# Where the fourth norm's residual is made, and seven smaller moves: a three-layer kernel on one core

## The chip, the cores and the metric

The kernel runs on one core of a Trainium2 chip. The core has a matrix engine (TensorE, PE in the profile), a vector engine (VectorE, DVE), an activation engine (ScalarE, ACT), a general engine (GpSimd, POOL), an engine that only issues transfers (SyncE, SP), and 16 DMA engines. Each engine runs its own list of instructions in order; an instruction can wait for semaphores that others raise. The metric is the device time of one execution in microseconds (us).

## The reference

The input x has 16 batches of 256 tokens of 128 numbers, 4,096 tokens in all. Four layers are added to it one after the other, each with a layer norm ahead:

```python
x = x + attention(layernorm(x))         # 16 heads of 8, softmax
x = x + recurrence(layernorm(x))        # gated cell over 32 steps, then tanh
x = x + linear_attention(layernorm(x))  # 16 heads, rope, elu features, sums instead of softmax
n = layernorm(x)
w, idx = top_k(softmax(n @ Wr + br), 2)                  # 2 of 16 experts for each token
w = w / sum(w)
x = x + n + sum_k w_k * (gelu(n @ W1[idx_k] + b1[idx_k]) @ W2[idx_k] + b2[idx_k])
```

The last line is the one to note: the residual inside the expert layer is the *normalized* token n, so the output is x + n + the two expert results. With the mean m and the root r of a token's variance, n is x·r − m·r, so x + n is x·(1 + r) − m·r: a multiplication and an addition per token, with two numbers per token.

## The kernel before

X, the whole stream of tokens, stays in on-chip memory as 32 blocks of 128 tokens, two blocks to a batch. The program has these stretches, in order of time in the profiled execution:

- **First attention and recurrence, 0 to 308 us.** A software pipeline over the batches, iterations n = −2 to 20, each of eight sub-steps. TensorE makes scores twice: once with queries as rows for VectorE to find the maxima (L682 into L456), once for ScalarE's exponential (L656 into L574). The maxima go to memory and come back as three rows of the stacked queries (SP, L310 and L321), and the scores for the exponential of a batch wait for that load. GpSimd splits queries and keys into bf16 parts, which SP also stores and loads again (`write_parts`, L300, then L332). GpSimd makes the norm `xn` (L361 and L363). `setup()` (L349 to L354) makes four constants of the recurrence on GpSimd, in iteration 3.
- **Linear attention, fourth norm and routing, 308 to 454 us**, called the loop here. Iterations n = 0 to 20; in one iteration different batches are at different stages, batch n − 2 at its features, n − 3 at the attention's output, n − 5 at the fourth norm, n − 6 at the choice of experts. Norm 3 of one batch and norm 4 of another share a tile `root`: GpSimd makes the power (L1126), VectorE corrects it in four small steps, the last of which is L1165. From `root`, ScalarE makes `xn` (L1385, norm 3) and `pay` (L1420, norm 4). The chain of ScalarE's iteration is `KVones` (L1369), `odds` (L1377), `xn`, `hT`, `on3T` (L1398, which needs TensorE's transposes of VectorE's `on`, L1270), `xn3T`, `ex`, `rl` (L1411), `pay`, `qfT`, `xn4T`. VectorE's `feat` (L1333) needs `ex` and `rl`. VectorE's `z` (L1266) needs `odds`.
- For the routing, TensorE adds up how many tokens went to each expert (`p_r`, L1548 to L1550). VectorE makes places from it (`place`, L1282), the running count (L1291), and from these the row `pos` to which GpSimd scatters each token's normalized copy `pay` (L1117, four scatters per batch). VectorE also adds `pay` to X (L1319).
- **Plan, 454 to 470 us.** From the counts, VectorE's `plan_tiles` (L1001 to L1039) makes a table of 40 pairs of tiles, each tile of one expert; SP and ScalarE store padding rows behind each expert's tokens (`fill_pads`, L1041); TensorE runs 30 idle products (L1742) while it waits.
- **Experts, 470 to 586 us.** For each pair SP loads the rows (L1659), TensorE transposes and multiplies, ScalarE applies gelu, VectorE copies the experts' weights (L1687) four pairs ahead and makes y (L1695), GpSimd scatters y to each token's slots (L1633, 80 scatters).
- **Tail, 586 us to the end.** SP gathers the two results of each token (L1668), VectorE adds them to X (L1702 and L1704), SP stores X (L1671), in eight pieces each.

The order of the work on each engine is the order in which the code is written; there is no scheduler. A signal `s.at(b)` is the value of a semaphore after batch b.

Of the kernel before, what the change touches and what calls it, by code (L numbers as in the profile page):

```python
# [13 lines left out]
P = 128  # L14
# [136 lines left out]
def attention_and_recurrence(nc, ctx, t, out_dbg=None):  # L151
# [8 lines left out]
    with ExitStack() as scope:  # L160
# [119 lines left out]
        def _(sp):  # L280
            xv = t["x_dram"].rearrange("(n p) d -> p n d", p=P)
            sp.dma_start(X[:, 0:2, :], xv[:, 0:2, :]).then_inc(x_in[0].sem, 16)
            sp.dma_start(X[:, 2:4, :], xv[:, 2:4, :]).then_inc(x_in[1].sem, 16)
# [3 lines left out]
            sp.dma_start(X[:, 4:8, :], xv[:, 4:8, :]).then_inc(x_in[2].sem, 16)  # L287

            def iteration(n, r):
                for step in range(5):  # L290

                    for dst, src in t["w2_loads"][2 * step:2 * step + 2] if at(n, step + 1) else []:
                        sp.dma_start(dst[tuple(slice(None) for _ in dst.shape)], src).then_inc(t["w2"]["loaded"].sem, 16)
# [40 lines left out]
                if at(n, 1):  # L334
                    sp.dma_start(X[:, 20:2 * B, :], xv[:, 20:2 * B, :]).then_inc(x_in[0].sem, 16)
# [9 lines left out]
        def _(pool):  # L345
# [36 lines left out]
            def iteration(n, r):  # L382
# [35 lines left out]
                if at(n, 3):  # L418
                    setup()
# [134 lines left out]
        def _(act):  # L554
# [11 lines left out]
            def iteration(n, r):  # L566
                for s in range(8):
# [18 lines left out]
                    if s == 1 and active(n, -1):  # L586
# [13 lines left out]
                        if at(n, 1):  # L600
                            act.dma_start(X[:, 8:20, :], t["x_dram"].rearrange("(n p) d -> p n d", p=P)[:, 8:20, :]).then_inc(x_in[3].sem, 16)
# [45 lines left out]
        def _(pe):  # L647
# [66 lines left out]
            def for_act(n, r, s):  # L714
# [13 lines left out]
                if s == 1 and active(n, -1):  # L728
# [119 lines left out]
            def iteration(n, r):  # L848
# [4 lines left out]
                for s in range(8):  # L853

                    if active(n, 2):
                        if s == 0:
                            pe.wait_ge(maxrow_in.sem, maxrow_in.at(n - 2))
                        scores(n - 2, (r - 2) % RING, s)
                    b, q, u, on_now = unit_of(n, r, s)
# [18 lines left out]
                    else:  # L878
                        for_act(n, r, s)
# [22 lines left out]
IDLE_TURNS = 30  # L902
FILL = 3
EXPERT = HID + 2 + 2 * D
# [3 lines left out]
def linear_attention_and_routing(nc, ctx, t):  # L908
# [5 lines left out]
    with ExitStack() as scope:  # L914
# [15 lines left out]
        mv, root = [tmp(f"mv_{r}", [P, 2 * TT, 3]) for r in range(PAIR)], [tmp(f"root_{r}", [P, 4, 2 * TT]) for r in range(PAIR)]  # L930
        xn3 = [tmp(f"xn3_{r}", [P, TT, D]) for r in range(PAIR)]
# [15 lines left out]
        place, mine = tmp("place", [P, TT, E]), tmp("mine", [P, TT, TOP, E])  # L947
        pos = [tmp(f"pos_{r}", [P, TT, TOP], U32) for r in range(STORED)]
        nup = [count, tmp("count_b", [P, E])]
# [41 lines left out]
        def plan_tiles(dve):  # L991
# [9 lines left out]
            then(dve.tensor_tensor(full[:, :], count[:, :], w["region"][:, :], ALU.subtract))  # L1001
# [39 lines left out]
        def fill_pads(eng, q):  # L1041
# [3 lines left out]
            for pair in range(q, E // 2, 2):  # L1045
                word = eng.value_load(endi[0:1, 2 * pair:2 * pair + 1], min_val=0, max_val=(TOKENS << END_BITS) + TOKENS)
                for k in range(2):
# [4 lines left out]
                        .then_inc(pads_first.sem if pair < FIRST_PADS // 2 else pads[q].sem, 16)  # L1052

        def banks_free(pe):
# [22 lines left out]
        def _(sp):  # L1077
# [9 lines left out]
            fill_pads(sp, 0)  # L1087
# [61 lines left out]
        def _(dve):  # L1149
# [20 lines left out]
            def iteration(n, r):  # L1170
# [105 lines left out]
                if active(n, 5):  # L1276
# [4 lines left out]
                    ranks = p_r[:, 64:64 + TT * E].rearrange("p (i e) -> p i e", i=TT)  # L1281
                    dve.tensor_tensor(place[:, :, :], ranks, wide(nup[o][:, :].rearrange("p (o e) -> p o e", o=1), [P, TT, E]), ALU.add)\  # L1282
# [7 lines left out]
                if active(n, 5):  # L1290
                    dve.tensor_tensor(nup[r][:, :], p_r[:, 96:96 + E], nup[o][:, :], ALU.add).then_inc(pos_s.sem, 1)  # L1291
# [7 lines left out]
                if active(n, 5):  # L1299
                    b = n - 5  # L1300
                    dve.wait_ge(pos_s.sem, pos_s.at(b, 2))
# [574 lines left out]
```

## Time and profile before

| | |
|---|---|
| three timed runs | 605.43, 610.13, 611.54 us (median 610.13) |
| profiled execution | 609.49 us, span 607.7 us |
| mean granted TensorE clock | 0.917 of full |
| busy: TensorE, VectorE, GpSimd, ScalarE | 497.6, 411.7, 361.9, 344.0 us |

The span is what the profiler recorded; 1.8 us lie around it. The busy times are sums over stretches that have different limits. A line number in a profile row is a line of the kernel before. In a row of the timeline the number in brackets is how long the engine stood idle before the instruction, and what it was that ended the wait.

### The profile page before, as it was taken

The page shows a single profiled execution, that of the slowest core. Times are in us where ns is not written, and L with a number is a line of the kernel's source. Part 1 is how long each engine was busy: PE and PEld are TensorE (multiplying, and loading weights), DVE is VectorE, ACT ScalarE, POOL GpSimd, SP SyncE. Part 2 cuts the span into 40 slices and gives each one's busy share as a digit, 9 for nine tenths or more (in the row PEclk, how much of TensorE's full clock was granted, in tenths as well). Part 3 has the DMA queues.
Part 4 walks back from the last instruction along what each step waited for, and adds up shares of the span by engine and source line. Part 5 has one row for each costly group of instructions (what it writes and reads, how often), then busy time and mean ns, then how long its engine had stood idle before and what let it go on. Part 6 is the DMA issues. An engine that isn't in the chain of part 4 may idle for free. (4 is left out here: it accounts for less than half of the span.)

```text
span 607.7 us, 14282 instructions
## 1 busy us (share of the span) xinstructions
PE 497.6 (82%) x4164; PEld 334.2 (55%) x4164; DVE 411.7 (68%) x1070; ACT 344.0 (57%) x733; POOL 361.9 (60%) x605
## 2 busy tenths in 40 slices
PE   4757889999999999998877888888764899899800
PEld 3523445555555555444555566665544798888800
DVE  6776868888788888872235899999757255545206
ACT  2026767777777777667524677766531476555500
POOL 3555777777777777533230177777564277777750
PEclk8769999999999999999987999998655999999965
DMA  3667443433333433300044011111114333333229
GB/s 104 173 166 194 117 112 87 113 103 101 105 89 97 108 97 104 109 4 5 1 141 144 1 37 36 37 41 35 32 37 110 81 94 95 95 96 91 72 78 344
DMA packets 66460, 55.97 MB, mean 92 GB/s; under 512 B 8523, under 2 KB 59872, under 8 KB 66400
## 3 DMA queue, kind: packets, MB, share of 16 engines
q1 hardware_dynamic: 58584, 45.13, 27.5%
q0 software_dynamic: 4608, 8.47, 4.2%
q10 hardware_dynamic: 3208, 1.65, 1.1%
q8 instruction: 28, 0.46, 0.3%
q14 instruction: 32, 0.26, 0.2%
HBM read 30.54 MB, written 25.71 MB: 93 GB/s over the span
## 5 line engine op out<-in xcount | busy, mean ns | idle before, releaser
L456 DVE TENSOR_REDUCE negmax<-p_dve 128x4 f32<-128x1024 f32 x128 | 156.2, 1223 | 46.7 <-PE p_dve L682 45.0
L574 ACT ACTIVATE probs<-p_exp 128x1024 f32<-128x1024 f32 x128 | 130.7, 1021 | 29.5 <-PE p_exp L656 29.0
L1633 POOL DMA_INDIRECT back<-XN2T,rows x80 | 82.2, 1028 | 40.1 <-issue 22.6
L1117 POOL DMA_INDIRECT disp<-pay,pos x64 | 69.6, 1087 | 32.2 <-DVE pos L1316 18.5
L673 PE MATMUL p_out<-probs,V 128*32 128x256 f32 x1024 | 75.2, 388 | 0.0
L656 PE MATMUL p_exp<-QS,KS 64*128 64x256 bf16 x512 | 50.6, 276 | 11.2 <-ACT probs L574 5.8
L682 PE MATMUL p_dve<-KS,QS 61*128 61x256 bf16 x512 | 51.2, 280 | 9.8 <-DVE negmax L456 9.7
L1723 ACT ACTIVATE hid<-p_qkv,own 128x128 f32<-128x128 f32 x160 | 45.6, 368 | 22.4 <-PE p_qkv L1763 19.0
L1763 PE MATMUL p_qkv<-XN2T,own 128*128 128x128 f32 x320 | 43.0, 277 | 2.5 <-ACT XN2T L1713 2.5
L1687 DVE COPY own<-expert 128x578 f32 x80 | 35.5, 487 | 11.4 <-issue 11.1
L1763 PEld LDWEIGHTS p_qkv<-XN2T,own 128*128 128x128 f32 x320 | 38.8, 191 | 3.6 <-ACT XN2T L1713 3.4
L673 PEld LDWEIGHTS p_out<-probs,V 128*32 128x32 f32 x1024 | 23.4, 108 | 25.9 <-issue 20.4
L1126 POOL TENSOR_TENSOR root<-root,power 128x4 f32<-128x4 f32 x19 | 19.6, 1034 | 29.1 <-DVE root L1351 27.9
L656 PEld LDWEIGHTS p_exp<-QS,KS 64*128 64x128 bf16 x512 | 14.6, 94 | 39.3 <-ACT probs L574 16.8
L682 PEld LDWEIGHTS p_dve<-KS,QS 61*128 61x128 bf16 x512 | 22.5, 96 | 21.5 <-DVE negmax L456 16.6
L76 POOL TENSOR_SCALAR root<-mv 128x2 f32<-128x2 f32 x32 | 6.1, 191 | 43.3 <-DVE mv L448 42.1
L630 ACT ACTIVATE gate<-p_misc,gates_bh 128x256 f32<-128x256 f32 x31 | 13.1, 470 | 21.4 <-PE p_misc L793 19.3
L78 POOL TENSOR_TENSOR root<-root,power 128x2 f32<-128x2 f32 x32 | 22.7, 708 | 2.7
L373 POOL CAST maxpart<-negmax 128x32 bf16<-128x32 f32 x16 | 3.3, 209 | 32.0 <-DVE negmax L456 32.0
L1713 ACT ACTIVATE XN2T<-p_ta 128x256 f32<-128x256 f32 x20 | 7.7, 383 | 25.7 <-PE p_ta L1751 25.7
L361 POOL TENSOR_TENSOR xn<-X,mv 128x256 f32<-128x256 f32 x30 | 18.6, 620 | 5.2 <-POOL root L107 2.1
L1369 ACT ACTIVATE KVones<-p_qkv 128x256 f32<-128x256 f32 x16 | 6.1, 383 | 26.8 <-issue 16.7
(267 smaller groups left out, 1212.8 us busy)
## 6 DMA issues: line engine op xcount, KB each, us to landing
scratch<-part SPq DMA_DIRECT2D x32, 192.0 KB, 2.1
KS<-scratch SPq DMA_DIRECT2D x32, 192.0 KB, 3.2
QS<-scratch SPq DMA_DIRECT2D x32, 192.0 KB, 4.2
rows<-disp SPq DMA_DIRECT2D x80, 65.0 KB
scratch<-part SPq DMA_DIRECT2D x32, 128.0 KB, 1.9
own<-back SPq DMA_DIRECT2D x8, 512.0 KB, 6.4
expert<-in_W_dram SPq DMA_DIRECT2D x1, 2064.0 KB, 8.8
scratch<-part SPq DMA_DIRECT2D x32, 64.0 KB, 1.8
```

Of the source, the lines that this page charges most:

```text
L78: pool.tensor_tensor(y, v, t["power"][:, 0:TT], ALU.pow).then_inc(mark.sem, 1)
L456: dve.tensor_reduce(negmax[q][:, i, :, 2 * hp:2 * hp + 2], p_dve[buf][:, :].rearrange("p (v w k) -> p v w k", v=HALF, k=S), AX.X, ALU.max, ...
L574: act.activation(probs[s % 4][:, :, :, :].rearrange("p v w q -> p (v w q)"), p_exp[:, :], ACT.Exp)\
L656: mm = pe.matmul(p_exp[:, (2 * v + w) * S:(2 * v + w + 1) * S], KS[q][rows, h, kt * P:(kt + 1) * P], QS[q][rows, h, :], start=True, stop=True)
L673: mm = pe.matmul(p_out[32 * j:32 * j + 32, 0:S], values[:, first:first + 32], probs[s % 4][:, j % HALF, j // HALF, :], start=(s % 4 == 0), ...
L682: mm = pe.matmul(p_dve[buf][:, (2 * v + w) * S:(2 * v + w + 1) * S], QS[q][rows, h, i * P:(i + 1) * P], KS[q][rows, h, :], start=True, sto ...
L1117: pool.indirect_dma_start(out=disp, out_offset=bass.IndirectOffsetOnAxis(ap=pos[q][:, i, k:k + 1], axis=0), in_=pay[q][:, k, i, :], in_off ...
L1126: pool.tensor_tensor(root[q][:, 0, :], root[q][:, 3, :], t["power"][:, :], ALU.pow).then_inc(power_s.sem, 1)
L1633: pool.indirect_dma_start(out=back, out_offset=bass.IndirectOffsetOnAxis(ap=rows[r][:, h, D + 1:ROW].bitcast(U32), axis=0), in_=y[r][:, h, :],
L1687: done = dve.tensor_copy(own[r][:, h, :], w["expert"][:, bass.ds(es[h], 1), :].rearrange("p o c -> p (o c)"))
L1723: done = act.activation(hid[q][:, h, c, :], p_hid[q % 2][:, (2 * h + c) * P:(2 * h + c + 1) * P], ACT.Gelu, bias=own[q][:, h, HID + c:HID ...
L1763: mm = pe.matmul(p_hid[q % 2][:, (2 * h + c) * P:(2 * h + c + 1) * P], own[q][:, h, c * P:(c + 1) * P], xT[q][:, h * P:(h + 1) * P], start ...
```

## The change

1. **The residual.** VectorE's `X += pay` leaves the loop. Instead ScalarE copies the two numbers per token (r and −m·r) of each batch to a tile `kept` at the start of its iteration, after a wait for the last root step; and VectorE makes X·(1 + r) − m·r for all 32 blocks in the expert stage, at its fifth step (`LATE_NORM = 4`), behind the fifth copy of weights and ahead of the first y. The final sums wait for it.
2. **One sum.** `place` becomes 128x48, places and new counts in one addition; the separate count is gone.
3. **Pads.** SP stores three pairs of experts (was four), ScalarE five. In the expert stage SP waits for the table alone, loads its first word, and then waits for pads, constants and scatters.
4. **Idle products.** Ten go ahead of the plan's transposes; those behind it become 18 (was 30).
5. **Layout.** A partition holds two neighbouring tokens of a batch, so loads and stores of X run over 1,024 bytes for 512. The tables cosf and sinf are loaded in two transfers each to match.
6. **Fill, iteration 1.** SP's load of the maxima goes ahead of `write_parts`; on TensorE the transposes of the maxima go ahead of a set of maxima, and a projection comes one sub-step later.
7. **Constants sooner.** `setup()` runs in iteration 2.

The diff, cut to its core:

```diff
@@ first attention @@
-            xv = t["x_dram"].rearrange("(n p) d -> p n d", p=P)
-            sp.dma_start(X[:, 0:2, :], xv[:, 0:2, :]).then_inc(x_in[0].sem, 16)
+            xv = t["x_dram"].rearrange("(b p i) d -> p b (i d)", p=P, i=TT)
+            sp.dma_start(X[:, 0:2, :].rearrange("p (b i) d -> p b (i d)", i=TT), xv[:, 0:1, :]).then_inc(x_in[0].sem, 16)
...
-                if active(n, -1):
+                if active(n, -1) and not at(n, 1):
                     write_parts(n + 1, (r + 1) % RING, 3, ((1, 0, 3, 5), (0, 1, 3, 5)))
                     write_parts(n + 1, (r + 1) % RING, 4, ((1, 0, 0, 3), (0, 2, 5, 6)))
                 if active(n, 1):
...
                         sp.dma_start(QS[q][row:row + PARTS, :, :], max_rows[:, u * H // HALF:(u + 1) * H // HALF, :]).then_inc(maxrow_in.sem, 16)
+                if active(n, -1) and at(n, 1):
+                    write_parts(n + 1, (r + 1) % RING, 3, ((1, 0, 3, 5), (0, 1, 3, 5)))
+                    write_parts(n + 1, (r + 1) % RING, 4, ((1, 0, 0, 3), (0, 2, 5, 6)))
...
-                if at(n, 3):
+                if at(n, 2):
                     setup()
...
-                if s == 1 and active(n, -1):
+                if s == (2 if at(n, 1) else 1) and active(n, -1):
...
+                    if s == 4 and at(n, 1):
+                        for_act(n, r, s)
@@ linear attention and routing: VectorE @@
-                    dve.tensor_tensor(place[:, :, :], ranks, wide(nup[o][:, :].rearrange("p (o e) -> p o e", o=1), [P, TT, E]), ALU.add)\
+                    dve.tensor_tensor(place[b % PAIR][:, :, :], ranks, wide(taken.rearrange("p (o e) -> p o e", o=1), [P, TT + 1, E]), ALU.add)\
                         .then_inc(pos_s.sem, 1)
...
-                if active(n, 5):
-                    dve.tensor_tensor(nup[r][:, :], p_r[:, 96:96 + E], nup[o][:, :], ALU.add).then_inc(pos_s.sem, 1)
...
-                if active(n, 5):
-                    b = n - 5
-                    dve.tensor_tensor(X[:, bass.ds(2 * b, 2), :], X[:, bass.ds(2 * b, 2), :], pay[b % STORED][:, 0, :, 0:D], ALU.add).then_inc(res.sem, 1)
@@ ScalarE @@
+                if active(n, 5):
+                    b = n - 5
+                    act.wait_ge(nw.sem, nw.at(b + 3))
+                    act.activation(kept[:, b, :, :], root[r][:, 0:3:2, TT:2 * TT], ACT.Copy).then_inc(kept_s.sem, 1)
                 if active(n, 3):
...
-            fill_pads(act, 1)
+            fill_pads(act, (1, 3, 5, 7, 6))
@@ TensorE @@
+            pe.wait_ge(o_s.sem, o_s.at(B - 1))
+            for _ in range(IDLE_AT_PLAN):
+                pe.matmul(p_kvo[:, 0:P], ident[:, :], ident[:, :], start=True, stop=True)
             pe.wait_ge(plan.sem, plan.at(0, PLAN_STEPS))
@@ experts @@
-        for q in range(STORED):
-            sp.wait_ge(t["sent"][q].sem, t["sent"][q].at((B - 1 - q) // STORED))
-        sp.wait_ge(w["loaded3"].sem, w["loaded3"].at(0))
-        sp.wait_ge(pads_first.sem, pads_first.at(0))
         sp.wait_ge(table.sem, 1)
...
+            if isinstance(i, int) and i == 0:
+                sp.wait_ge(w["loaded3"].sem, w["loaded3"].at(0))
+                sp.wait_ge(pads_first.sem, pads_first.at(0))
+                for q in range(STORED):
+                    sp.wait_ge(t["sent"][q].sem, t["sent"][q].at((B - 1 - q) // STORED))
...
+            if isinstance(i, int) and i == LATE_NORM:
+
+                dve.tensor_scalar(t["kept"][:, :, 0, :], t["kept"][:, :, 0, :], 1.0, None, ALU.add).then_inc(up_s.sem, 1)
+                dve.wait_ge(up_s.sem, up_s.at(0))
+                for n in range(2 * B):
+                    b, one = divmod(n, TT)
+                    dve.tensor_scalar(X[:, n, :], X[:, n, :], t["kept"][:, b, 0, one:one + 1], t["kept"][:, b, 1, one:one + 1], ALU.mult, ALU.add)\
+                        .then_inc(res.sem, 1)
...
-            sp.dma_start(ov[:, c * NB:(c + 1) * NB, :], X[:, c * NB:(c + 1) * NB, :]).then_inc(out_done.sem, 16)
+            sp.dma_start(ov[:, c * NB // TT:(c + 1) * NB // TT, :], X[:, c * NB:(c + 1) * NB, :].rearrange("p (b i) d -> p b (i d)", i=TT)).then_inc(out_done.sem, 16)
...
+            dve.wait_ge(res.sem, res.at((c + 1) * NB - 1))
```

How instructions stand, at three places. First ScalarE, one iteration of the loop, before:

```order
L1369 ACTIVATE KVones<-p_qkv 128x2x128
L1377 ACTIVATE odds<-best 128x1 x2
L1385 ACTIVATE xn_0<-X,root 128x128 x2
L1392 ACTIVATE hT<-p_h,bo 128x256
L1398 ACTIVATE on3T<-p_tb 128x256
L1404 ACTIVATE xn3T<-p_ta 128x256
L1410 ACTIVATE ex<-rot 128x512
L1411 ACTIVATE rl<-rot 128x512
L1420 ACTIVATE pay<-X,root 128x2x128 x2
```

The same stretch of ScalarE's iteration with the change:

```order
L1373 ACTIVATE kept<-root 128x4
L1382 ACTIVATE KVones<-p_qkv 128x2x128
L1390 ACTIVATE odds<-best 128x1 x2
L1398 ACTIVATE xn_0<-X,root 128x128 x2
L1405 ACTIVATE hT<-p_h,bo 128x256
L1411 ACTIVATE on3T<-p_tb 128x256
L1417 ACTIVATE xn3T<-p_ta 128x256
L1423 ACTIVATE ex<-rot 128x512
L1424 ACTIVATE rl<-rot 128x512
L1431 ACTIVATE pay<-X,root 128x2x128 x2
```

`kept` is the first instruction of the iteration; `KVones` and `odds` stand behind it, and the rest is as it was.

VectorE, from `on` to `feat` in the loop, before (`count` and `count_b` are the two buffers of the running count):

```order
L1270 TENSOR_TENSOR on<-p_kvo,den 128x256
L1275 RECIPROCAL z<-z 128x2
L1282 TENSOR_TENSOR place<-p_r,count_b 128x32
L1289 TENSOR_TENSOR rot<-t 128x512
L1291 TENSOR_TENSOR count<-p_r,count_b 128x16
L1298 BN_STATS mv<-X 128x6
L1302 TENSOR_TENSOR mine<-hot,place 128x64
L1310 TENSOR_TENSOR pay<-odds,z 128x4
L1316 TENSOR_REDUCE pos<-mine 128x4
L1319 TENSOR_TENSOR X<-X,pay 128x256
L1324 TENSOR_TENSOR X<-p_u,X 128x256
L1333 SCALAR_TENSOR_TENSOR feat<-ex,rl 128x512
```

The same stretch of VectorE's iteration with the change:

```order
L1281 TENSOR_TENSOR on<-p_kvo,den 128x256
L1286 RECIPROCAL z<-z 128x2
L1296 TENSOR_TENSOR place<-p_r,place 128x48
L1303 TENSOR_TENSOR rot<-t 128x512
L1310 BN_STATS mv<-X 128x6
L1314 TENSOR_TENSOR mine<-hot,place 128x64
L1322 TENSOR_TENSOR pay<-odds,z 128x4
L1328 TENSOR_REDUCE pos<-mine 128x4
L1333 TENSOR_TENSOR X<-p_u,X 128x256
L1342 SCALAR_TENSOR_TENSOR feat<-ex,rl 128x512
```

The count and the `X<-X,pay` addition are gone, and `place` has 48 columns; nothing has changed places.

TensorE, from the last routing product to the first expert pair, before:

```order
L1550 MATMUL p_r<-sel,ones 128x16
L1564 MATMUL p_h<-ident,here 1x80 x2
L1742 MATMUL p_tb<-ident 128x128 x30
L1751 MATMUL p_ta<-ident,rows 128x128 x2
L1763 MATMUL p_qkv<-XN2T,own 128x128 x4
```

The same stretch of TensorE's list with the change:

```order
L1561 MATMUL p_r<-sel,ones 128x16
L1574 MATMUL p_kvo<-ident 128x128 x10
L1578 MATMUL p_h<-ident,here 1x80 x2
L1767 MATMUL p_tb<-ident 128x128 x18
L1776 MATMUL p_ta<-ident,rows 128x128 x2
L1788 MATMUL p_qkv<-XN2T,own 128x128 x4
```

The idle products stand in two groups, 10 ahead of the plan's transposes and 18 behind them.

## Rows read from the trace of the kernel before

**Rows 1.** Windows, middle of the loop: length, each engine's busy time, clock, DMA share, GB/s.

```profile
360.00:380.00 20.00, 17.99 (x104) 12.28 (x102) 19.61 (x99) 15.57 (x42) 15.11 (x15) 1.00 0.11 38
```

**Rows 2.** Timeline of VectorE, one loop iteration: start, duration, instruction, [idle before <-releaser].

```profile
382.25 0.15 DVE L1165 SCALAR_TENSOR_TENSOR root<-mv,root 128x4 f32<-128x4 f32 x1
...
382.82 0.15 DVE L1266 TENSOR_TENSOR z<-odds 128x2 f32<-128x2 f32 x1
...
383.99 0.17 DVE L1291 TENSOR_TENSOR count<-p_r,count_b 128x16 f32<-128x16 f32 x1
384.07 0.42 DVE L1298 BATCH_NORM_STATS2 mv<-X 128x6 f32<-128x256 f32 x1
...
384.79 0.42 DVE L1319 TENSOR_TENSOR X<-X,pay 128x256 f32<-128x256 f32 x1
385.12 0.42 DVE L1324 TENSOR_TENSOR X<-p_u,X 128x256 f32<-128x256 f32 x1
385.57 0.69 DVE L1333 SCALAR_TENSOR_TENSOR feat<-ex,rl 128x512 f32<-128x512 f32 x1
...
389.54 0.15 DVE L1165 SCALAR_TENSOR_TENSOR root<-mv,root 128x4 f32<-128x4 f32 x1
```

**Rows 3.** Timeline of ScalarE, the same iteration.

```profile
381.67 0.38 ACT L1369 ACTIVATE KVones<-p_qkv 128x256 f32<-128x256 f32 x1 [1.51 <-issue]
381.95 0.47 ACT L1377 ACTIVATE odds<-best 128x1 f32<-128x1 f32 x2
382.43 0.88 ACT L1385 ACTIVATE xn<-X,root 128x128 f32<-128x128 f32 x2
...
383.84 0.38 ACT L1398 ACTIVATE on3T<-p_tb 128x256 f32<-128x256 f32 x1 [0.17 <-PE p_tb L1449]
...
384.91 0.63 ACT L1411 ACTIVATE rl<-rot 128x512 f32<-128x512 f32 x1
```

**Rows 4.** Timeline of ScalarE, end of the routing.

```profile
457.89 0.20 ACT L1437 ACTIVATE warm<-fill 128x1 f32<-128x1 f32 x1
```

**Rows 5.** Timeline of TensorE, the same iteration: transposes of `on`.

```profile
383.37 0.44 PE L1449 MATMUL p_tb<-ident,on 128*128 128x128 f32 x2 [0.23 <-DVE on L1270]
```

**Rows 6.** Timeline of GpSimd, iteration 2 of the first attention.

```profile
63.36 0.21 POOL L373 CAST maxpart<-negmax 128x32 bf16<-128x32 f32 x1 [5.86 <-DVE negmax L456]
```

**Rows 7.** Waits, 60 to 100 us: total, times, longest.

```profile
PE p_misc L711 <- POOL xn L363: 1.7, 1, 1.7
```

**Rows 8.** Timeline of TensorE, iteration 1: first scores.

```profile
41.88 0.61 PE L656 MATMUL p_exp<-QS,KS 64*128 64x256 bf16 x4 [1.64 <-DMA QS<-max_rows]
```

**Rows 9.** Timeline of all engines, plan and first expert pair.

```profile
464.44 9.06 PE L1742 MATMUL p_tb<-ident 128*128 128x128 f32 x60 [1.57 <-DVE tablei L1039]
465.45 4.16 DVE L1687 COPY own<-expert 128x578 f32 x10 [1.20 <-issue]
469.38 14.44 SPq L1659 DMA_DIRECT2D rows<-disp  x16
...
479.16 0.42 DVE L1695 TENSOR_TENSOR XN2T<-p_kvo,rows 128x256 f32<-128x256 f32 x1 [9.55 <-PE p_kvo L1778]
```

**Rows 10.** One source line, L92: duration min/median/max, first and last start, form.

```profile
L92 DVE TENSOR_SCALAR xn<-X,mv,root x4: 340/343/349, 6.3 to 304.0; 128x128 f32<-128x128 f32 x4
```

**Rows 11.** Page part 5: busy, mean ns of one | idle before, releaser.

```profile
L1633 POOL DMA_INDIRECT back<-XN2T,rows x80 | 82.2, 1028 | 40.1 <-issue 22.6
```

**Rows 12.** Windows of the tail: the gathers, then the output stores.

```profile
594.00:596.00 2.00, 0.00 (x0) 0.00 (x0) 1.97 (x4) 0.00 (x0) 0.00 (x0) 0.50 1.03 424
604.00:606.00 2.00, 0.00 (x0) 0.00 (x0) 0.00 (x0) 0.00 (x0) 0.00 (x0) 0.50 1.15 345
```

**Rows 13.** Windows, before the clock leaves its full level.

```profile
418.00:420.00 2.00, 0.79 (x8) 0.48 (x7) 2.00 (x20) 1.63 (x5) 1.66 (x2) 1.00 0.10 33
```

**Rows 14.** Timeline of VectorE, `on` of two iterations at the lower clock.

```profile
427.92 0.41 DVE L1270 TENSOR_TENSOR on<-p_kvo,den 128x256 f32<-128x256 f32 x1
...
437.23 0.42 DVE L1270 TENSOR_TENSOR on<-p_kvo,den 128x256 f32<-128x256 f32 x1
```

More of the change, by code:

```diff
@@ L878, in iteration @@
                     else:
-                        for_act(n, r, s)
+                        if not (s == 4 and at(n, 1)):
+                            for_act(n, r, s)
                         for_dve(n, r, s)
@@ L946, in linear_attention_and_routing @@
         sel = [tmp(f"sel_{r}", [P, 2 + TT, E], BF16) for r in range(PAIR)]
-        place, mine = tmp("place", [P, TT, E]), tmp("mine", [P, TT, TOP, E])
+        place, mine = [tmp(f"place_{r}", [P, TT + 1, E]) for r in range(PAIR)], tmp("mine", [P, TT, TOP, E])
         pos = [tmp(f"pos_{r}", [P, TT, TOP], U32) for r in range(STORED)]
-        nup = [count, tmp("count_b", [P, E])]
+        counts = place[(B - 1) % PAIR][:, TT, :]
         p_h, p_ta, p_tb, p_qkv = psum("p_h"), psum("p_ta"), psum("p_tb"), psum("p_qkv", 1024)
@@ L1000, in plan_tiles @@
             dve.wait_ge(pos_s.sem, pos_s.at(B - 1))
-            then(dve.tensor_tensor(full[:, :], count[:, :], w["region"][:, :], ALU.subtract))
+            then(dve.tensor_tensor(full[:, :], counts, w["region"][:, :], ALU.subtract))
             then(dve.tensor_copy(endi[:, :], full[:, :]))
@@ L1039, in plan_tiles, with fill_pads @@
             dve.tensor_copy(tablei[:, :, :], tablef[:, :, 0:TILES]).then_inc(table.sem, 1)
-        def fill_pads(eng, q):
+        def fill_pads(eng, pairs):
             eng.wait_ge(plan.sem, plan.at(0, 4))
             eng.wait_ge(fill_set.sem, fill_set.at(0))
-            for pair in range(q, E // 2, 2):
+            for pair in pairs:
                 word = eng.value_load(endi[0:1, 2 * pair:2 * pair + 1], min_val=0, max_val=(TOKENS << END_BITS) + TOKENS)
@@ L1051, in fill_pads @@
                     eng.dma_start(disp[bass.ds(place, P), :], w["fill"][:, :])\
-                        .then_inc(pads_first.sem if pair < FIRST_PADS // 2 else pads[q].sem, 16)
+                        .then_inc(pads_first.sem if pair < FIRST_PADS // 2 else pads[pair % 2].sem, 16)
         def banks_free(pe):
@@ L1280, in iteration @@
                         dve.wait_ge(t["count_set"].sem, 2)
-                    ranks = p_r[:, 64:64 + TT * E].rearrange("p (i e) -> p i e", i=TT)
-                    dve.tensor_tensor(place[:, :, :], ranks, wide(nup[o][:, :].rearrange("p (o e) -> p o e", o=1), [P, TT, E]), ALU.add)\
+                    ranks = p_r[:, 64:64 + (TT + 1) * E].rearrange("p (i e) -> p i e", i=TT + 1)
+                    taken = place[(b - 1) % PAIR][:, TT, :] if b else count[:, :]
+                    if b:
+                        dve.wait_ge(pos_s.sem, pos_s.at(b - 1, 1))
+                    dve.tensor_tensor(place[b % PAIR][:, :, :], ranks, wide(taken.rearrange("p (o e) -> p o e", o=1), [P, TT + 1, E]), ALU.add)\
                         .then_inc(pos_s.sem, 1)
```

56 lines of the change are left out of this document (31 added, 25 removed).

## The prediction

> **What bounds the kernel now.** I read the stretches first, then each engine's instructions in order of time within one iteration, then the waits. The change touches four stretches: the start of the first attention (0 to 80 us), the loop of the linear attention and the routing (308 to 454), the plan with the first expert pair (454 to 481), and the tail (586 to the end). Most edits are in the loop, so that comes first.
>
> In the middle of the loop VectorE is busy 19.61 of 20 us, and TensorE has the full clock [rows 1]. That reads as "VectorE bounds; whatever leaves it is gained, 16 times". The order in time says more. From one last root step (L1165) to the next is 389.54 − 382.25 = 7.29 us [rows 2]. It divides at `feat` (L1333), 385.57. From `feat` to the next L1165 VectorE runs 3.97 us with hardly a gap. From L1165 to `feat`, 3.32 us, there is a second chain on ScalarE: `xn` starts at 382.43, just behind L1165's end (382.25 + 0.15), then `hT`, `on3T`, `xn3T`, `ex`, and `rl`, which ends at 384.91 + 0.63 = 385.54 [rows 2, 3]. `feat` needs `rl` and starts 0.03 later. VectorE itself would have been free at nearly the same time: its `X` add at L1324 has a busy time of 0.42, but the `X` add ahead of it let the next start after 385.12 − 384.79 = 0.33, so it was free at 385.45 [rows 2]. Thus the ScalarE branch and the VectorE branch end within 0.1 us of one another. Shortening one alone gains 0.1 us at most, and lengthening either lengthens the loop.
>
> **Loop, what is removed.** VectorE loses the add `X += pay` (L1319, 0.33 us from start to start) and the count (L1291, 384.07 less 383.99 by the next start, at most its busy 0.17) [rows 2]; the place becomes 128x48 for 128x32. Both removed instructions stand between L1165 and `feat`, on the branch that has to wait for `rl` anyway. By themselves they are worth at most 0.12 us per iteration (385.57 − 385.45).
>
> **Loop, what is added.** ScalarE's iteration now begins with `kept` (128x4), which waits for L1165. Before, `KVones` ran at 381.67 and the two `odds` at 381.95, while L1165 was still to come, and `xn` found ScalarE free when L1165 was done [rows 3]. Now both stand behind `kept`, and so behind L1165. Prices from start to start: `kept` has no row. The nearest is the smallest ScalarE activation, `warm` 128x1, 0.20 us busy [rows 4]. `KVones` is followed after 381.95 − 381.67 = 0.28 although it is busy 0.38 [rows 3], so 0.10 of an instruction lies under its successor; I take 0.20 − 0.10 = 0.10. Its bounds: nothing, and 0.24 (half of the 0.47 of two `odds`). So with K = 382.43: `KVones` at K + 0.10, `odds` at K + 0.38, their end at K + 0.85 = 383.28. `xn` can start at about K + 0.76, when the second `odds` has 0.10 left.
> - `z` (L1266) needs `odds`. It ran at 382.82 [rows 2] and now cannot before 383.31: +0.49. `on` follows it on VectorE, TensorE's transposes of `on` already waited for it [rows 5], and `on3T` waited for these [rows 3]. So `on3T` moves from 383.84 by +0.49 to 384.33.
> - The ScalarE side gives the same: `xn` 0.76 later, less the 0.17 that `on3T` waited and the 0.09 by which `hT` overlaps, is +0.50.
>
> From there `rl` and `feat` shift by +0.50. VectorE's own branch, +0.49 at `z` and −0.41 by the removals, stays inside that. The ten full iterations n = 6 to 15 cost 0.49 each, 4.9; n = 5, where `odds` do not run yet, half of it, 0.25; n = 16 to 18, without a new batch but still with `odds` and `on`, 0.49 each, 1.5; n = 19 some 0.2. Sum **+6.9 us**. With `kept` at nothing it is 0.39 x 14 = +5.5, at 0.24 it is 0.63 x 14 = +8.8; I keep +4 to +9, as the early and late iterations may hide theirs. At the last two batches +0.48 through `odds` and −0.41 by the removals cancel.
>
> **Start.** `setup()` ran on GpSimd ahead of a batch's `xn`, and TensorE waited for that `xn` 1.7 us, once [rows 7]. One iteration sooner it lies in front of the cast at 63.36, where GpSimd was idle 5.86 us [rows 6]: its cover is more than three times the 1.7. Bounds 0 (if the constants' loads are late there) and −1.7; I take **−1.7**, since the wait had this one releaser. In the fill (n = 1) the first scores waited 1.64 us for the loaded maxima [rows 8]. Their load now goes ahead of the stores of the next batch's parts on SP's queue, and their transposes ahead of maxima on TensorE. Against that, batch 2's parts, stores and loads come later by about as much, and ScalarE's big load of X stands beside them. Bounds 0 and −1.6; I take **−0.9**. Sum −2.6.
>
> **Plan and first pair.** TensorE's idle products at 464.44 lasted 9.06 us for 30 turns [rows 9]; 18 turns take 5.4 and end near 469.9, and the first rows, issued by SP at 469.38, become the bound, which would let the first pair start over 1 us sooner. But VectorE now does the late norm before the first y. Its copies of weights start at 465.45 and take 4.16 [rows 9]: 469.61. Then `kept` + 1, about 0.1, and 32 instructions of 128x128. The same form took 343 ns [rows 10]; less the 0.09 that consecutive ones overlap (0.42 against 0.33 above), 0.258 each, 8.3 us: 478.0. The first y stood at 479.16, so it can come 1.1 us sooner, not more; VectorE is what was freed and is taken again. From that y on GpSimd's 80 scatters of 1,028 ns and their gaps [rows 11] fill the time until 586, so the end moves with the first y: **−1.1**, bounds 0 (late norm without overlap: 32 x 0.343 = 11.0, y at 480.7, then even +1.5) and −2. The pads' other split is taken at nothing: they lie under the plan and the weight copies; if they were late, the rows of the first pair would be, by up to a pad's share of the 6.7 us.
>
> **Tail.** The output store moved 345 GB/s until its end, when VectorE had long been done, while the gathers ahead of it moved 424 [rows 12]. Its runs grow from 512 to 1,024 bytes. 2.1 MB at 345 take 6.1 us, at 424 4.9; I take −1.0, bounds 0 and −1.2. The Trainium skill ("DMA: Bandwidth & Descriptors", Specifications) speaks against this: it puts full line rate at 512 bytes and above, and the limit of the memory per core at some 358 GB/s. By that the store is already at its rate and the tail gains nothing, and the sum would be 1.0 higher. The rows show 424 beside 345, so reads at least pass that limit, and I stay with −1.0. The loads of X and of the tables in longer runs lie under other work.
>
> **Sum.** 6.9 − 2.6 − 1.1 − 1.0 = +2.2 on the profiled execution's 609.49 (0.1% under the median, 610.13): **611.7 us**. This kernel's runs spread by 1%, so a change below 1% is not told from none.
>
> **Rivals.**
> 1. VectorE alone bounds the loop (for it: 19.61 of 20 busy). Then `kept` is hidden and the removals count in full, −0.41 x 16 = −6.6: 609.5 − 6.6 − 4.7 = **598**. Against it: `feat` starts 0.03 after `rl` in the iterations I read. 12%.
> 2. `kept` costs the loop little, because `KVones` and `odds` can shift without `on` becoming late, or other slack closes; loop near 0: 609.5 − 4.7 = **605**. 16%; half of it is faster by over 1%.
> 3. TensorE's clock falls in the main loop. At 418 to 420, 0.79 of 2 us busy, TensorE stood for lack of `sel`, and right behind that the clock left its full level [rows 13]; from 428 to 437 an iteration took 437.23 − 427.92 = 9.31 us [rows 14] for 7.29 at full. The change lengthens the stand before `on`'s transposes from 0.23 [rows 5] by some 0.5 in each iteration. If the clock leaves 2.4 GHz by the middle of the loop, seven iterations cost 2.0 more: **625**. It decides once a stand of 0.7 us per iteration suffices. Against it: TensorE stays busy 17.99 of 20 [rows 1], about 17 of 20 after. 16%.
>
> My forecast, loop +4 to +9 at full clock, 606 to 616: 56%. **Chances**: faster by over 1% (under 604.0) rival 1 and half of rival 2, 20%; slower by over 1% (over 616.2) rival 3 and the top of the forecast, 19%; within 1% the rest, 61%. Range 601 to 622: rival 1 and the worse half of rival 3 lie outside.
>
> **What would show it.** Loop: from one last root step to the next some 7.8 us for 7.29, `kept` 0.03 behind L1165, `z` waiting for `odds` and `feat` for `rl`; a period of 6.9 is rival 1, 7.3 rival 2. Start: TensorE's wait of 1.7 us for GpSimd's `xn` gone. First pair: y directly behind the late norm, near 482 with the stretches before it shifted by +4.3. Tail: the store's rate above 345. Wrong at once if the clock falls earlier than at 420 plus the shift, or if scores in the fill wait longer than before.

## The result

The change made the kernel slower: 616.92 us (613.96 to 619.24, 4 runs) against 607.84 us (605.43 to 611.54, 4 runs), ratio 1.0125, 95% interval 1.0081 to 1.0170. The ratio is estimated from all the runs; it is not the quotient of the two medians. Timed again it was 613.41 us (10 runs) against 608.33, ratio 1.0097, interval 1.0062 to 1.0132. I had forecast 611.7, 601 to 622: sign and range held, but the loss is 5 to 9 us and not 2, on the border of the 1% that I called no change. The first median lies above 616.2, to which I had given 19%; the second lies in the 606 to 616 that I thought most likely.

The profiled execution of the change took 613.96 us, span 611.0, clock 0.928. **The loop.** First VectorE, one iteration, the rows that answer to [rows 2]:

```profile
376.69 0.15 DVE L1176 SCALAR_TENSOR_TENSOR root<-mv,root 128x4 f32<-128x4 f32 x1
...
377.75 0.16 DVE L1277 TENSOR_TENSOR z<-odds 128x2 f32<-128x2 f32 x1 [0.36 <-ACT odds L1390]
...
379.97 0.42 DVE L1333 TENSOR_TENSOR X<-p_u,X 128x256 f32<-128x256 f32 x1 [0.22 <-PE p_u L1483]
380.50 0.69 DVE L1342 SCALAR_TENSOR_TENSOR feat<-ex,rl 128x512 f32<-128x512 f32 x1
...
384.47 0.15 DVE L1176 SCALAR_TENSOR_TENSOR root<-mv,root 128x4 f32<-128x4 f32 x1
```

Then ScalarE in the same iteration, answering to [rows 3]:

```profile
376.88 0.20 ACT L1373 ACTIVATE kept<-root 128x4 f32<-128x4 f32 x1 [2.28 <-DVE root L1176]
376.99 0.37 ACT L1382 ACTIVATE KVones<-p_qkv 128x256 f32<-128x256 f32 x1
377.25 0.47 ACT L1390 ACTIVATE odds<-best 128x1 f32<-128x1 f32 x2
377.62 0.87 ACT L1398 ACTIVATE xn<-X,root 128x128 f32<-128x128 f32 x2
...
378.78 0.39 ACT L1411 ACTIVATE on3T<-p_tb 128x256 f32<-128x256 f32 x1
...
379.84 0.63 ACT L1424 ACTIVATE rl<-rot 128x512 f32<-128x512 f32 x1
```

And TensorE's transposes of `on`, answering to [rows 5]:

```profile
378.31 0.44 PE L1460 MATMUL p_tb<-ident,on 128*128 128x128 f32 x2 [0.70 <-DVE on L1281]
```

`kept` ends ScalarE's wait at L1176, the last root step; `KVones` and `odds` follow it, and `xn` starts 0.78 after the root step's end (376.69 + 0.15), where it started 0.03 after it. `z` now waits 0.36 for `odds`, and TensorE's stand, its idle time, ahead of `on` is 0.70 where it was 0.23. `feat` starts 3.81 after the root step (3.32 before), and the period is 384.47 − 376.69 = 7.78.

**Start.** GpSimd, with `setup()` from 58.70, answering to [rows 6]:

```profile
58.70 0.32 POOL L352 MEMSET zeros<- 128x256 f32 x1
...
65.35 0.21 POOL L376 CAST maxpart<-negmax 128x32 bf16<-128x32 f32 x1 [3.69 <-DVE negmax L459]
```

TensorE in the fill, answering to [rows 8]; then the next waits of the same kind:

```profile
42.96 0.61 PE L659 MATMUL p_exp<-QS,KS 64*128 64x256 bf16 x4 [0.46 <-DMA QS<-max_rows]
...
50.79 0.39 PE L685 MATMUL p_dve<-KS,QS 61*128 61x256 bf16 x4 [0.83 <-DVE negmax L459]
...
59.57 0.39 PE L659 MATMUL p_exp<-QS,KS 64*128 64x256 bf16 x4 [1.05 <-DMA QS<-max_rows]
```

The four constants fit into GpSimd's idle time, and TensorE's wait of 1.7 us for GpSimd's `xn` is no longer among the waits from 60 to 100 us. The first scores wait 0.46 for the maxima where they waited 1.64, but a set of maxima at 50.79 now waits 0.83.

**Plan and first pair**, all engines, answering to [rows 9]:

```profile
468.33 0.23 DVE L1048 CAST tablei<-tablef 1x160 int32<-1x160 f32 x1
...
468.76 5.70 PE L1767 MATMUL p_tb<-ident 128*128 128x128 f32 x36 [1.56 <-DVE tablei L1048]
469.90 4.16 DVE L1703 COPY own<-expert 128x578 f32 x10 [1.33 <-issue]
473.62 12.59 SPq L1675 DMA_DIRECT2D rows<-disp  x14
...
474.19 8.29 DVE L1711 TENSOR_SCALAR X<-X,kept 128x128 f32<-128x128 f32 x32
...
476.34 0.44 PE L1776 MATMUL p_ta<-ident,rows 128*128 128x128 f32 x2 [1.88 <-DMA rows<-disp]
...
477.26 1.16 PE L1788 MATMUL p_qkv<-XN2T,own 128*128 128x128 f32 x8 [0.47 <-ACT XN2T L1738]
...
482.40 0.41 DVE L1719 TENSOR_TENSOR XN2T<-p_kvo,rows 128x256 f32<-128x256 f32 x1
```

The 32 instructions of the late norm took 8.29 us, the weights' copies ahead of them 4.16, and the first y stands directly behind. TensorE stood 1.88 us ahead of the first rows. Before, its idle products lasted until the rows had come, and the transposes of the rows followed without a wait:

```profile
473.34 0.38 PE L1751 MATMUL p_ta<-ident,rows 128*128 128x128 f32 x2
```

**Tail**: a window of the output stores, answering to [rows 12], last column GB/s:

```profile
607.00:609.00 2.00, 0.00 (x0) 0.00 (x0) 0.00 (x0) 0.00 (x0) 0.00 (x0) 0.50 1.09 385
```

The store runs at 385 GB/s where it ran at 345.

**By stretch.** The table takes the start times of six kinds of instruction from the traces and shows the time between them (us): the fifth cast of a batch's maxima (GpSimd), the first, fourth, 15th and 19th last root step, the table of tiles (`tablei`), GpSimd's first scatter of results, and VectorE's last sum. For the change four profiles are to hand, for the kernel before two; the variant is the second experiment below.

| stretch | before | change | copy ahead of `pay` |
|---|---|---|---|
| to the fifth cast of maxima | 95.6, 96.8 | 95.7, 93.6, 95.4, 94.9 | 94.7 |
| to the fourth root step | 242.7, 239.7 | 242.0, 241.4, 242.3, 240.5 | 241.3 |
| 11 periods of the loop | 80.4, 80.5 | 86.1, 86.1, 86.2, 86.0 | 80.9 |
| to the last root step | 33.2, 33.2 | 32.2, 32.9, 35.0, 33.7 | 30.5 |
| to the table of tiles | 12.1, 12.1 | 12.2, 12.2, 12.2, 12.2 | 11.9 |
| to the first scatter | 16.4, 16.5 | 15.3, 15.5, 18.8, 17.8 | 15.4 |
| to the last sum | 121.5, 122.0 | 122.2, 124.0, 122.7, 123.5 | 122.7 |
| to the end of the span | 5.7, 5.7 | 5.1, 5.0, 5.1, 5.1 | 5.0 |

One row carries most of the result: 11 periods cost 5.7 us more in the profiles of the change, 0.52 each. Of the others the last (−0.7) and the fifth (+0.15) differ clearly; the rest differ between two profiles of one kernel as much as between the two kernels.

### The profile page after: what moved, and what is told of

It is laid out like the page before. It is cut to its first block and busy times, and to the rows that moved or that the text cites. A ratio compares the mean times of both kernels' runs of the same rounds, so it can differ in the third digit from the quotient of the medians.

```text
span 611.0 us, 14316 instructions
## 1 busy us (share of the span) xinstructions
PE 498.3 (82%) x4160; PEld 334.3 (55%) x4160; DVE 415.9 (68%) x1071; ACT 343.3 (56%) x749; POOL 357.6 (59%) x605
## 5 line engine op out<-in xcount | busy, mean ns | idle before, releaser
L1128 POOL DMA_INDIRECT disp<-pay,pos x64 | 63.6, 994 | 39.4 <-DVE pos L1328 26.0
L659 PEld LDWEIGHTS p_exp<-QS,KS 64*128 64x128 bf16 x512 | 14.6, 94 | 37.4 <-ACT probs L577 16.5
L633 ACT ACTIVATE gate<-p_misc,gates_bh 128x256 f32<-128x256 f32 x31 | 13.1, 471 | 21.4 <-PE p_misc L796 19.3
L1373 ACT ACTIVATE kept<-root 128x4 f32<-128x4 f32 x16 | 3.3, 205 | 37.2 <-DVE root L1176 37.2
L364 POOL TENSOR_TENSOR xn<-X,mv 128x256 f32<-128x256 f32 x30 | 18.6, 621 | 5.2 <-POOL root L107 1.9
L738 PE MATMUL p_misc<-xn1T,Wqk 128*128 128x256 f32 x64 | 20.9, 455 | 1.0 <-ACT xn1T L588 0.9
```

Of the source, the lines that this page charges most:

```text
L659: mm = pe.matmul(p_exp[:, (2 * v + w) * S:(2 * v + w + 1) * S], KS[q][rows, h, kt * P:(kt + 1) * P], QS[q][rows, h, :], start=True, stop=True)
L738: mm = pe.matmul(p_misc[:, j * S:(j + 1) * S], Wqk[:, j, :], xn1T[qc][:, :], start=True, stop=True)
L1128: pool.indirect_dma_start(out=disp, out_offset=bass.IndirectOffsetOnAxis(ap=pos[q][:, i, k:k + 1], axis=0), in_=pay[q][:, k, i, :], in_off ...
```

## The experiments

**The change again.**

> The change once more, as the measure for the others on this chip. From the runs so far: 1.008 to 1.017 of before, loop period (from one last root step to the next, full clock) 7.8 us against 7.3. Theory A (the copy's place): the slower time comes from the 0.5 us per period, about 6 us in all, and the rest of the difference between runs from where the clock leaves its full level near the end of the loop. Theory B (the clock): most of it comes from the clock leaving its full level earlier in the loop; then runs with a low mean clock are the long ones and the profile of a long run shows half clock before 420 us.

Measured: 1.0097 (1.0062 to 1.0132). Its profile has the same 7.83 us per period, all at full clock; theory A's 0.5 us stands, and B has no part in these 11 periods.

**The copy just ahead of `pay`.**

```diff
-                if active(n, 5):
-                    b = n - 5
-                    act.wait_ge(nw.sem, nw.at(b + 3))
-                    act.activation(kept[:, b, :, :], root[r][:, 0:3:2, TT:2 * TT], ACT.Copy).then_inc(kept_s.sem, 1)
...
                     act.wait_ge(nw.sem, nw.at(b + 3))
+                    act.activation(kept[:, b, :, :], root[r][:, 0:3:2, TT:2 * TT], ACT.Copy).then_inc(kept_s.sem, 1)
                     if b >= STORED:
```

> The change, but ScalarE's copy to kept stands just ahead of pay, behind rl, in place of at the start of its iteration. Theory A: KVones and odds run ahead of the last root step again, the period falls from 7.8 to 7.2 us (0.1 under before, because the X add is gone), and the time falls by 0.5 to 0.6 times 13 = 7 us against the change: about 1.000 of before or just under. Theory B: the period falls too, but the time only by as much as the clock holds. Rival (VectorE bounds once the copy is out of the way): period 6.9 us, about 0.992 of before.

Measured: 604.8 us, 0.9943 (0.9914 to 0.9973), 8.6 us under the change on the same chip. VectorE, one iteration:

```profile
380.05 0.15 DVE L1176 SCALAR_TENSOR_TENSOR root<-mv,root 128x4 f32<-128x4 f32 x1
...
382.85 0.42 DVE L1333 TENSOR_TENSOR X<-p_u,X 128x256 f32<-128x256 f32 x1 [0.22 <-PE p_u L1480]
383.39 0.69 DVE L1342 SCALAR_TENSOR_TENSOR feat<-ex,rl 128x512 f32<-128x512 f32 x1
...
387.36 0.15 DVE L1176 SCALAR_TENSOR_TENSOR root<-mv,root 128x4 f32<-128x4 f32 x1
```

ScalarE in the same iteration:

```profile
382.73 0.63 ACT L1420 ACTIVATE rl<-rot 128x512 f32<-128x512 f32 x1
383.25 0.20 ACT L1424 ACTIVATE kept<-root 128x4 f32<-128x4 f32 x1
383.35 1.08 ACT L1428 ACTIVATE pay<-X,root 128x256 f32<-128x256 f32 x2
```

The period is 7.31 here, 7.35 in the mean. `feat` again starts 0.03 behind the end of `rl`, and what VectorE saved stands as a wait of its `X` add for TensorE's `p_u`. So the place of one instruction cost the 0.5 us; a period of 6.9, the VectorE-bound rival, did not appear. Of the 8.6 us, some 5.2 stand in the 11 periods; by the table the last iterations give most of the rest (30.5 us for 32.2 to 35.0).

**The kernel before with the copy at the start, and nothing else.**

```diff
+                if active(n, 5):
+                    b = n - 5
+                    act.wait_ge(nw.sem, nw.at(b + 3))
+                    act.activation(kept[:, b, :, :], root[r][:, 0:3:2, TT:2 * TT], ACT.Copy)
                 if active(n, 3):
```

> The kernel before with the copy to kept at the start of ScalarE's iteration as its only edit (nothing reads kept). Theory A: period 7.3 + 0.5 = 7.8 us, 14 iterations, +6 to +7 us: 1.010 to 1.012 of before. If the loss in the change comes from its other edits, 1.000 to 1.002.

Measured: 617.46 us, 1.0152 (1.0112 to 1.0191). ScalarE:

```profile
376.00 0.20 ACT L1365 ACTIVATE kept<-root 128x4 f32<-128x4 f32 x1 [2.34 <-DVE root L1166]
376.11 0.37 ACT L1374 ACTIVATE KVones<-p_qkv 128x256 f32<-128x256 f32 x1
...
376.75 0.86 ACT L1390 ACTIVATE xn<-X,root 128x128 f32<-128x128 f32 x2
```

It shows the same order of starts as in the change, and 11 periods take 85.5, 0.46 more each than before. One added instruction of 0.2 us makes the kernel 9 us slower. Its profile shows 5.0 of them in these periods; it is of the shortest of the six runs, 614.93 us, and where the rest of the 9 stands was not located.

**No copy at all.** The edit takes the copy's four lines away and sets `kept` to zero once, so the output leaves out the token n.

> The change without the 16 copies to kept, which holds zeros: the output leaves out the norm's part n of the residual. It shows what the loop gains from VectorE's removals alone. Forecast (feat waits for rl on ScalarE anyway): period 7.2 us, 0.1 less than before, the whole 0.997 to 1.000 of before. Rival (VectorE alone bounds): period 6.9 us, 6.6 us off the loop, 0.988.

Measured: 0.9927 (0.9898 to 0.9956). VectorE:

```profile
382.16 0.42 DVE L1334 TENSOR_TENSOR X<-p_u,X 128x256 f32<-128x256 f32 x1 [0.22 <-PE p_u L1480]
382.70 0.77 DVE L1343 SCALAR_TENSOR_TENSOR feat<-ex,rl 128x512 f32<-128x512 f32 x1
```

11 periods take 81.0, the same as with the copy ahead of `pay` and 0.05 each more than before: two additions fewer on VectorE gain nothing in the loop, since `X` waits 0.22 for `p_u` and `feat` for `rl` instead. Between this and the first variant lies no measurable difference, so the copy is free where it stands behind `rl`.

**The copy ahead of `xn`.** The same four lines, moved from the start of the iteration to between `odds` and `xn`.

> The change, but ScalarE's copy to kept stands behind KVones and odds, just ahead of xn. Theory A (the cost is that KVones and odds have to wait for the last root step with it): only the copy's own 0.10 us lies on the branch to feat, period 7.4 us, the time 0.4 times 13 = 5 to 6 us below the change's, 0.997 of before. Rival (the copy itself, its wait or its read of root is what costs): period stays near 7.8, as slow as the change.

Measured: 0.9949 (0.9917 to 0.9982). ScalarE:

```profile
382.04 0.47 ACT L1386 ACTIVATE odds<-best 128x1 f32<-128x1 f32 x2
382.51 0.20 ACT L1390 ACTIVATE kept<-root 128x4 f32<-128x4 f32 x1
382.63 0.86 ACT L1398 ACTIVATE xn<-X,root 128x128 f32<-128x128 f32 x2
```

`xn` stands 0.12 behind `kept`, and 11 periods take 81.1, 7.37 each, 0.02 more than with the copy ahead of `pay`. So the copy's own time ahead of `xn` is about 0.1, and hardly any of it reached the period; nearly all of the 0.5 was `KVones` and `odds` held behind its wait.

**The order in the fill undone**, on the variant with the copy ahead of `pay`:

```diff
-                if active(n, -1) and not at(n, 1):
+                if active(n, -1):
...
-                if s == (2 if at(n, 1) else 1) and active(n, -1):
+                if s == 1 and active(n, -1):
...
-                    if s == 4 and at(n, 1):
-                        for_act(n, r, s)
```

> The faster variant (copy just ahead of pay) with the change's order in the fill (iteration 1 of the first attention) undone. My prediction gave that order 0.9 us, which would make this 0.1 to 0.2% slower than the faster variant, 0.995 to 0.996 of before. From the profiles of the change the new order gains nothing (14.6 to 15.1 us between the first two casts of maxima with the old order, 15.0 to 15.3 with the new one): then 0.993 to 0.995.

Measured: 601.59 us, 0.9896 (0.9860 to 0.9932). TensorE's two waits for loaded maxima:

```profile
42.26 0.61 PE L656 MATMUL p_exp<-QS,KS 64*128 64x256 bf16 x4 [1.18 <-DMA QS<-max_rows]
...
57.49 0.39 PE L656 MATMUL p_exp<-QS,KS 64*128 64x256 bf16 x4 [0.78 <-DMA QS<-max_rows]
```

With the old order they are 1.18 and 0.78; in the change 0.46 and 1.05, and the 0.83 ahead of the maxima comes on top. From the first to the fifth cast of maxima it takes 59.6 us here, 59.5 in the last experiment, and 60.4 to 61.2 in eight of nine profiles with the new order (62.4 in the ninth, whose clock fell once more at 49 us). The order that I gave 0.9 us costs 0.9 to 1.7 in these profiles. The clock does not explain it: with the old order it is at half from 26 to 47 us in both, with the new one it comes back to full for 3 us in between. The intervals of the two ratios overlap (0.9896 and 0.9943, on two chips), so the times alone would not show it. Part of the gain that I had priced belonged to one execution: in the second profile of the kernel before, below, the first of these waits was 1.15 and not 1.64.

**Idle products in the last iterations**, on the same variant, for n = 16 to 18, ahead of the wait for `sel`:

```diff
+                    for _ in range(4):
+                        pe.matmul(p_h[:, 0:P], ident[:, :], ident[:, :], start=True, stop=True)
```

> The faster variant (copy just ahead of pay) with four idle products of TensorE per iteration for n = 16 to 18, in the place of the missing products of the recurrence's output, ahead of the wait for sel. If TensorE's stand of 1.0 to 1.3 us there is what lets the clock leave its full level in the last iterations, the clock holds until about n = 18, the iteration that took 8.5 us takes 7.4 and the time falls by 1 to 3 us: 0.989 to 0.993 of before. If it falls all the same, 0.994 to 0.997, since at half clock the idle products take longer than the stand.

Measured: 0.9918 (0.9880 to 0.9957), not to be told from the variant's 0.9943. Windows of that variant, then of this kernel (columns as in [rows 1]):

```profile
416.00:418.00 2.00, 0.76 (x7) 0.45 (x6) 2.00 (x19) 1.63 (x5) 1.57 (x2) 1.00 0.10 33
...
420.00:422.00 2.00, 2.00 (x5) 1.09 (x5) 1.53 (x4) 1.24 (x4) 1.00 (x2) 0.50 0.20 67
```

```profile
418.00:420.00 2.00, 1.75 (x15) 1.47 (x15) 2.00 (x18) 1.60 (x5) 1.67 (x2) 1.00 0.10 33
420.00:422.00 2.00, 1.64 (x10) 1.27 (x11) 1.78 (x9) 1.45 (x5) 1.38 (x1) 1.00 0.10 33
```

Without them TensorE was busy 0.76 of 2 us, and the clock was at half right behind; with them it was busy 1.75 and the full clock stayed. From the 15th to the 19th root step it took 29.1 for 30.5 us. But from the table of tiles to the first scatter it then took 16.8 for 15.4: the 1.4 us were lost again there, where the clock was at half in the first pair, as in the next profile.

**Two more profiles of the change.**

> The change once more, for a profile of a long run if chance gives one (its runs go from 611 to 619 us; both profiles so far, 614.0 and 612.5, have full clock from 330 to 430). Theory B for the difference between its runs: a run of 616 us or more has half clock in the loop before 430 us, which lengthens iterations from 7.8 to over 9 us. If a long run has full clock there too, its time went in another stretch, the start or the experts.

> As the look before it: the loop between the fourth and the fifteenth last root step takes 86.1 us at full clock; a longer one means that the clock fell inside it.

They took 619.41 and 615.75 us. In both the 11 periods are at full clock (86.2 and 86.0), so theory B falls for the main loop. It holds in part behind them: in the first the clock left its full level at 427 us, where in the first profile of the change it stayed until 434. What is long there is in the table above: the last iterations (35.0) and the first pair (18.8). The first pair in its trace:

```profile
480.25 0.44 PE L1776 MATMUL p_ta<-ident,rows 128*128 128x128 f32 x2 [2.94 <-DMA rows<-disp]
...
481.17 1.68 PE L1788 MATMUL p_qkv<-XN2T,own 128*128 128x128 f32 x8 [0.47 <-ACT XN2T L1738]
...
488.60 0.43 DVE L1719 TENSOR_TENSOR XN2T<-p_kvo,rows 128x256 f32<-128x256 f32 x1 [3.35 <-PE p_kvo L1803]
```

And windows of it, clock ahead of the last two columns:

```profile
478.00:480.00 2.00, 0.00 (x0) 0.00 (x0) 2.00 (x9) 0.00 (x0) 0.00 (x0) 1.00 0.44 67
...
482.00:484.00 2.00, 1.27 (x6) 0.87 (x5) 2.00 (x9) 1.12 (x5) 0.00 (x0) 0.50 0.32 71
```

TensorE stood 2.94 us ahead of the first rows; at 482 the clock was at half, the first products took 1.68 where they took 1.16 above, and from the rows to the first y it was 8.3 us. In the profile shown first it was 476.34 to 482.40, 6.1, at full clock behind a stand of 1.88. The kernel before had turns enough to reach the rows without a stand, and took 5.8 in both profiles.

**The kernel before again.**

> The kernel before once more, for its profile. Its runs fall in two groups, near 606.5 us at a mean clock of 0.926 and near 611 us at 0.917; the profile shown so far is of the second and has half clock from 314 to 330 us, where the loop begins. If that stretch makes the groups, a profile of the first group has the full clock there and reaches the third last root step (338.31 in the first profile) about 3 us sooner, near 335.

It took 609.44 us. The window where the loop begins, here, and then in the first profile of before:

```profile
316.00:320.00 4.00, 2.47 (x11) 1.39 (x12) 1.68 (x8) 2.02 (x5) 1.65 (x2) 1.00 1.09 364
```

```profile
316.00:320.00 4.00, 3.39 (x9) 2.38 (x10) 1.65 (x8) 1.69 (x4) 1.01 (x1) 0.50 1.09 356
```

From the first to the fourth root step it took 18.6 and 21.4 us. The stretch makes 3 us, as expected; but this run was 1 us later at the first root step, and its total lies between the two groups, with 2.9 us of it outside the span where the first profile had 1.8. So this stretch alone does not make the groups.

**24 idle turns in the change**, `IDLE_TURNS = 24` for 18.

> The change with 24 idle turns behind the plan (18 in the change, 30 before). In the change TensorE stands 0.8 to 2.9 us between the last turn and the first rows; in its two longest profiles the clock is at half from there and the first pair takes 7.8 and 8.4 us from the rows to its first y, in the others 5.9 to 6.1. If that stand is the cause: the stand falls below 1.2 us, the first pair takes about 6 us in this profile too, the runs above 617 us become rarer and the median falls by 0.5 to 1.5 us, to 1.007 to 1.009 of before. If the clock falls there for another reason, the spread of the runs and the median stay as they are, 1.010 to 1.012.

Measured: 1.0075 (1.0045 to 1.0105), against 1.0097 with 18, not to be told apart, and two runs of twelve were above 619. TensorE in its profile:

```profile
471.62 7.22 PE L1767 MATMUL p_tb<-ident 128*128 128x128 f32 x48 [1.56 <-DVE tablei L1048]
480.79 0.44 PE L1776 MATMUL p_ta<-ident,rows 128*128 128x128 f32 x2 [1.95 <-DMA rows<-disp]
```

The stand was still 1.95, because the rows came later. The six added turns took 1.5 us (7.22 for 5.70), but TensorE had the first rows 9.6 us after the table of tiles, where it had them after 8.0 in the first profile of the change. SP issues the load of the rows when the last normalized copies of the tokens have landed; its wait for them, in the first profile and in this one:

```profile
SPq L1668 <- DMA disp<-pay,pos: 3.0, 1, 3.0
SPq L1668 <- DMA disp<-pay,pos: 4.6, 1, 4.6
```

The first pair took 8.4 us. The experiment did not do what it was for, and that the stand costs the clock is not shown. In the three profiles without a stand (the kernel before, twice, and with the copy alone) the clock stayed full through the first pair. In the eleven with one it stayed full behind 0.75 to 1.92 us in six and fell behind 1.50 to 2.94 us in five: the length of the stand alone does not decide.

**All three together**: the copy ahead of `pay`, the old fill, 24 turns.

> All that the experiments point to in one kernel: the change with the copy to kept just ahead of pay, the fill in the old order, and 24 idle turns. The variant with 18 turns measured 0.986 to 0.993 of before; with the stand closed 0 to 1 us less: 0.987 to 0.990 of before. A result above 0.992 would say that the additional turns delay the first rows' transposes.

Measured: 606.24 us against 610.54, 0.9930 (0.9903 to 0.9958). It beats both kernels, but not the variant with 18 turns (0.9896 on another chip; the intervals overlap): its stand was 1.50, and the first pair again took 8.4 us. The ratio is above the 0.992 that I had named as the sign of turns that delay the rows' transposes; its trace shows that they do not, for they end 1.50 ahead of them. The lowest ratio measured is that of the change with the copy ahead of `pay` and the old fill; it is not told apart from the others with the copy ahead of `pay`.

## Why the prediction was right, and where it was not

- **The loop, right.** It was read off one place in the trace, where `feat` starts 0.03 after `rl` ends. Forecast +0.49 per iteration, measured +0.52; the copy's own 0.10, measured 0.11 and 0.12; removals at most 0.12, measured nothing. `X` being held by `p_u` was not foreseen, and stands where part of the 0.12 would have come.
- **`setup()`, right.** From the third to the fifth cast of maxima 30.4 us for 32.2, −1.8 for −1.7.
- **Late norm, right where the clock holds.** 8.29 us for the 8.3 forecast; the first scatter 1.0 sooner after the table for the 1.1, in two of the four profiles. The products that the first y needs ended 0.2 us ahead of it, at 482.19, so TensorE's limit and VectorE's nearly coincide.
- **Tail, mis-sized.** −0.7 for −1.0: the store reached 385 GB/s, not the 424 of the gathers. The Trainium skill ("DMA: Bandwidth & Descriptors", Specifications) puts full rate at 512 bytes and above; 345 against 385 GB/s for runs of 512 and 1,024 bytes in otherwise the same stores says that here it was not reached. The same table's limit of some 358 GB/s for the memory was passed.
- **Fill, wrong.** The step "batch 2's parts, stores and loads come later by about as much" was priced at under half of the 1.6; it took the whole gain and more.
- **Idle turns, wrong.** I took "18 turns take 5.4 and end near 469.9" as a gain that only VectorE covers, with the rows issued at 469.38 as the next bound. That left out the time from the issue to TensorE's first use of the rows, 473.62 to 476.34, 2.7 us, in most of which TensorE stands, and the clock behind it. In two of the change's four profiles, and in three of the variants', the clock fell there and the first pair took 7.5 to 8.4 us for 5.8 to 6.1.
- **Last iterations, missed.** Forecast some +1.7 from the 15th to the 19th root step; the four profiles give −1.0 to +1.8, and the clock leaves its full level at different places in them. With the copy out of the way it was 30.5 us for the 33.2 of before. Most of that stands in one iteration of 9.3 us, largely at half clock before, that took 7.2 at the full one; whether the removals are what kept the clock was not separated.
- **The base.** My sum stood on an execution whose loop began at half clock, 3 us that the change neither removes nor adds.

By the means of the table's rows the change costs −1.3, +0.3, +5.7, +0.3, +0.1, +0.4, +1.3, −0.7: +6.2 in all, between the two timed differences, +5.1 and +9.1. In the terms of my sum that is +6.1 for the loop (forecast +6.9), −1.0 for the start (−2.6), +1.7 for the plan, the first pair and the experts (−1.1), and −0.7 for the tail (−1.0). So the sum missed by 4 us, 2.8 of them between the table of tiles and the last sum and 1.6 in the start; that the total lies in the range owes something to the range's width. The +1.3 of the experts is two single events. In the profile of 615.75 us GpSimd waited 2.5 us for the second y, with TensorE's clock still at half; in that of 612.52 us one gather came 2.1 us late. Whether the change has a part in the second stays open. The late norm, the pads, the products ahead of the plan and the layout were not taken out one by one; their prices rest on the stretches alone.

## What to carry to other kernels

An instruction that waits can cost as much as all that stands ready behind it on its engine: put a copy of 0.2 us behind the work that does not need its input, not ahead. Where two engines' branches meet within 0.1 us, as here, removing work from the busier one gained nothing, however full its row looks. Before idle products of TensorE are cut, look at what they bridge to: behind a stand in their place the clock fell in five profiles of eleven, and never in the three where they reached the rows.

## What was not expected of the hardware

The granted clock went with much of the spread between runs of one kernel: of 27 runs of the kernel before on one chip, the shortest, 605.29 us, had a mean clock of 0.927, and one of 611.77 us had 0.911. The same first iterations of the loop took 18.6 us at 2.4 GHz and 21.4 where it had fallen to 1.2 GHz for part of them, in two executions of one program. In the same two the first cast of maxima came at 33.6 and 34.6 us, and from 18 to 22 us the clock was at 0.96 and 0.74 of full. Differences of 1 us between kernels were to be had only from stretches whose clock was the same in both traces.
